# Scan pieces of four states by 32 channels, with dt and u copied out through memory

## What was changed

A unit is now four states of 32 channels: partition `32*r + q` holds state `4*g + r` of channel `32*b + q` of the block. `B` and `C` need one row for each group of 32 partitions, in four groups `g`. `dt` and `u` have to be repeated on the four groups of partitions: they are stored to memory and loaded back into two buffers each. The sum over states takes four matmuls in a row with a stacked 32 by 32 identity, each into its own 32 partitions of the bank. The rings and the places of the steps are moved to suit: most steps of the front come 8 units earlier (16 half units on VectorE), and the `hc` ring has eight places.

```diff
+DB = 32
+NB = P // DB
+NG = DS * DB // P
-NHC = 6
+NHC = 8
...
             def load_bc(g):
                 def step(s):
 
-                    wait(sp, hc_ready, s * UNITS - (UNITS - (JT - 1) * DS - 4 * (g + 1)))
-                    n = slice(4 * g, 4 * g + 4)
+                    wait(sp, hc_ready, s * UNITS - (UNITS - (JT - 1) * DS - NB * (g + 1)))
                     for dst, at in ((b_bc, 0), (c_bc, DS)):
-                        src = d["bc"][at + 4 * g:at + 4 * g + 4, :].unsqueeze(0).to_broadcast([P, 4, L])
-                        sp.dma_start(dst[:, n, :], src).then_inc(bc_loaded[g], 16)
+                        for r in range(NB):
+                            src = d["bc"][at + NB * g + r:at + NB * g + r + 1, :].to_broadcast([DB, L])
+                            sp.dma_start(dst[r * DB:(r + 1) * DB, g, :], src).then_inc(bc_loaded[g], 16)
+                return step
+
+            def store_ud(j):
+                def step(s):
+
+                    wait_both(sp, u_ready, JT * s + j + 1, ud_loaded[j % 2], 128 * (2 * (s - 1) + j // 2 + 1))
+                    sp.dma_start(d["ud"][0, j, :, :], dt[:, j, :]).then_inc(ud_stored[j], 16)
+                    sp.dma_start(d["ud"][1, j, :, :], u[:, j, :]).then_inc(ud_stored[j], 16)
+                return step
+
+            def load_ud(j):
+                def step(s):
+                    sp.wait_ge(ud_stored[j], 32 * (s + 1))
+
+                    wait_both(sp, exp_done, UNITS * s + (j - 1) * DS, bx_ready, PAIRS * s + (j - 1) * DS // 2)
+                    for dst, k in ((dt_rep, 0), (u_rep, 1)):
+                        for r in range(NB):
+                            sp.dma_start(dst[r * DB:(r + 1) * DB, j % 2, :, :],
+                                         d["ud"][k, j, :, :].rearrange("(b q) l -> q b l", q=DB)).then_inc(ud_loaded[j % 2], 16)
                 return step
...
-                    front={1: [next_x], 40: [first_only(store_rows)], 51: [store_bc], 55: [load_bc(0)], 56: [load_bc(1)], 60: [load_bc(2)], 62: [load_bc(3)]},
-                    gates={}, back={13: [load_res]}, tail={2: [store_x1]}, scan=lambda s, n: None, scans_over=load_w1)
+                    front={1: [next_x], 40: [first_only(store_rows)], 43: [store_bc], 53: [store_ud(0), store_ud(1), load_ud(0)], 55: [load_bc(0)], 56: [load_bc(1)], 58: [load_ud(1)], 60: [load_bc(2)], 62: [load_bc(3)]},
+                    gates={2: [store_ud(2)], 8: [store_ud(3)], 15: [load_ud(2)], 31: [load_ud(3)]}, back={13: [load_res]}, tail={2: [store_x1]}, scan=lambda s, n: None, scans_over=load_w1)
...
-                nc.gpsimd.tensor_tensor(bx[:, q % NBX, :, :], u[:, j, :].unsqueeze(1).to_broadcast([P, 2, L]),
-                                        b_bc[:, st:st + 2, :], ALU.mult).then_inc(bx_ready, 1)
+                nc.gpsimd.tensor_tensor(bx[:, q % NBX, :, :], u_rep[:, j % 2, b:b + 2, :],
+                                        b_bc[:, g, :].unsqueeze(1).to_broadcast([P, 2, L]), ALU.mult).then_inc(bx_ready, 1)
...
-                nc.scalar.activation(ss[k % NSS][:, :], dt[:, j, :], ACT.Exp, scale=a_neg[:, j, st:st + 1],
+                nc.scalar.activation(ss[k % NSS][:, :], dt_rep[:, j % 2, b, :], ACT.Exp, scale=a_neg[:, j, b, g:g + 1],
                                      bias=zero_bias[:, 0:1]).then_inc(exp_done, 1)
...
             def state_sum(s, k):
 
-                j, st = divmod(k, DS)
-                if st == 0:
+                j, g, b = k // DS, k % DS // NB, k % NB
+                if b < NB - 1:
+                    return
+                if g == 0:
                     wait(pe, y_read, JT * s + j)
                 pe.wait_ge(hc_ready, UNITS * s + k + 1)
-                nc.tensor.matmul(ysum[:, :], ident[:, :], hc[:, k % NHC, :], start=(st == 0),
-                                 stop=(st == DS - 1)).then_inc(y_summed, 1)
+                for i in range(NB):
+                    last = nc.tensor.matmul(ysum[i * DB:(i + 1) * DB, :], fold[:, :], hc[:, (k - b + i) % NHC, :],
+                                            start=(g == 0), stop=(g == NG - 1))
+                last.then_inc(y_summed, NB)
...
-                nc.vector.tensor_tensor(hc[:, k % NHC, :], ss[k % NSS][:, :], c_bc[:, k % DS, :],
+                nc.vector.tensor_tensor(hc[:, k % NHC, :], ss[k % NSS][:, :], c_bc[:, k % DS // NB, :],
                                         ALU.mult).then_inc(hc_ready, 1)
...
-                    front=spread((22, norm_x), (50, [first_only(row_parts)]), (65, conv(0)), (70, conv(1)), (78, conv(2)), (82, conv(3)), (111, [add_dt(0)]), (113, [add_dt(1)])),
-                    gates=spread((15, [add_dt(2)]), (19, [add_dt(3)]), (36, [read_y(0)]), (67, [read_y(1)]), (97, [read_y(2)])),
+                    front=spread((6, norm_x), (36, [first_only(row_parts)]), (49, conv(0)), (54, conv(1)), (62, conv(2)), (66, conv(3)), (95, [add_dt(0)]), (97, [add_dt(1)]), (126, [add_dt(2)])),
+                    gates=spread((3, [add_dt(3)]), (36, [read_y(0)]), (67, [read_y(1)]), (97, [read_y(2)])),
```

More of the change, by code:

```diff
@@ L60, in wait_apart, with wait_both @@
     wait(engine, sem, value)
+def wait_both(engine, sem1, value1, sem2, value2):
+    both = [(sem, v if isinstance(v, int) else engine.to_reg(v)) for sem, v in ((sem1, value1), (sem2, value2))]
+    for sem, v in both:
+        wait(engine, sem, v)
 def used_before(k, ring, total):
@@ L120, in scan_program @@
         ln1_b = sb("ln1_b", [P, FT])
-        a_neg = sb("a_neg", [P, JT, DS])
+        a_neg = sb("a_neg", [P, JT, NB, NG])
+        fold = sb("fold", [P, DB])
         f2_b = sb("f2_b", [1, DM])
@@ L138, in scan_program @@
         u = sb("u", [P, JT, L])
-        b_bc, c_bc = (keep["wide"][:, k * DS * L:(k + 1) * DS * L].rearrange("p (n l) -> p n l", n=DS) for k in range(2))
-        bx = sb("bx", [P, NBX, 2, L])
+        wide = keep["wide"]
+        b_bc = wide[:, 0:2048].rearrange("p (g l) -> p g l", g=NG)
+        c_bc = wide[:, 2048:4096].rearrange("p (g l) -> p g l", g=NG)
+        u_rep = wide[:, 4096:8192].rearrange("p (k b l) -> p k b l", k=2, b=NB)
+        dt_rep = wide[:, 8192:12288].rearrange("p (k b l) -> p k b l", k=2, b=NB)
+        bx = wide[:, 12288:12288 + NBX * 2 * L].rearrange("p (k i l) -> p k i l", k=NBX, i=2)
         hc = sb("hc", [P, NHC, L])
@@ L175, in scan_program @@
         slot_i = sb("slot_i", [P, 2, TT], U32)
-        flat_b = b_bc[:, :, :].rearrange("p n l -> p (n l)")
+        flat_b = wide[:, 0:8192]
         w_mod = flat_b[:, 0:FT * 6 * DM].rearrange("p (k n) -> p k n", k=FT)
@@ L185, in scan_program @@
         sgn8 = flat_b[0:B, 7168:7168 + 2 * DM].rearrange("p (k n) -> p k n", k=2)
-        flat_c = c_bc[:, :, :].rearrange("p n l -> p (n l)")
+        flat_c = wide[:, 8192:16384]
         pad_rows = flat_c[:, 0:ROWS // P * RW].rearrange("p (k n) -> p k n", k=ROWS // P)
@@ L201, in scan_program @@
         bc_stored = sem("bc_stored")
-        bc_loaded = [sem(f"bc_loaded{g}") for g in range(4)]
+        bc_loaded = [sem(f"bc_loaded{g}") for g in range(NG)]
+        ud_stored = [sem(f"ud_stored{j}") for j in range(JT)]
+        ud_loaded = [sem(f"ud_loaded{k}") for k in range(2)]
         x1_stored = sem("x1_stored")
@@ L271, in scan_program @@
         tap_own = sem("tap_own")
-        NW = 26
+        NW = 27
         block = ctx.enter_context(nc.Block())
@@ L329, in prelude @@
                     (dt_b[:, :], t["dt_b"]),
-                    (a_neg[:, :, :], t["A_log"].rearrange("(j p) n -> p j n", p=P)),
+                    (a_neg[:, :, :, :].rearrange("p j b g -> p (j b g)"), t["A_log"]),
+                    (fold[:, :], t["fold"]),
                     (d_skip[:, :], t["D"]),
@@ L435, in step @@
                     pool.wait_ge(dt_ready, s * JT + j + 1)
+                    wait(pool, ud_stored[j], 32 * s)
                     nc.gpsimd.tensor_tensor(u[:, j, :], dt[:, j, :], xs[:, s % 2, j, :], ALU.mult).then_inc(u_ready, 1)
@@ L484, in products @@
                     return
-                q, j, st = k // 2, k // DS, k % DS
-                if st == 0:
-                    pool.wait_ge(u_ready, JT * s + j + 1)
-                if j == 0 and st % 4 == 0:
-                    pool.wait_ge(bc_loaded[st // 4], 32 * (s + 1))
+                q, j, g, b = k // 2, k // DS, k % DS // NB, k % NB
+                if k % DS == 0:
+                    pool.wait_ge(ud_loaded[j % 2], 128 * (2 * s + j // 2 + 1))
+                if j == 0 and b == 0:
+                    pool.wait_ge(bc_loaded[g], 128 * (s + 1))
                 wait(pool, scan_done, UNITS * s + 2 * (used_before(q, NBX, PAIRS) + 1))
-                nc.gpsimd.tensor_tensor(bx[:, q % NBX, :, :], u[:, j, :].unsqueeze(1).to_broadcast([P, 2, L]),
-                                        b_bc[:, st:st + 2, :], ALU.mult).then_inc(bx_ready, 1)
+                nc.gpsimd.tensor_tensor(bx[:, q % NBX, :, :], u_rep[:, j % 2, b:b + 2, :],
```

(50 more changed lines are left out.)

## The program it belongs to

```python
dt = softplus(dt_r @ dt_proj + dt_b)              # [L, 512]
u  = dt * xs
for state n of 16:
    h[t] = exp(dt[t] * A[:, n]) * h[t-1] + u[t] * B[t, n]
    y[t] += h[t] * C[t, n]
y = (y + D * xs) * silu(z)
```

## Where the time went without the edit

| | |
|---|---|
| median of 3 runs | 2210.83 us |
| span of the profiled execution | 2207.3 us |
| PE busy | 1671.7 us (76%) |
| DVE (VectorE) busy | 1586.0 us (72%) |
| POOL (GpSimd) busy | 1114.8 us (51%) |
| ACT (ScalarE) busy | 815.2 us (37%) |
| DVE busy from 275 to 450 us | 161.09 of 175 us |
| PE busy from 275 to 450 us | 133.10 of 175 us, granted clock 0.81 |
| DVE busy from 1500 to 2207 us | 230.77 of 707 us |
| DMA, whole span | 145.34 MB, mean 66 GB/s |

### One profiled run, no edit

One profiled execution on the slowest core, in us unless ns is written; L12 is line 12 of the kernel. 1 busy time (PEld: TensorE's weight loads), 2 busy tenths in 40 slices (PEclk: granted clock), 3 DMA queues, 4 the chain that ended last, 5 costly groups with the idle time before them and its releaser, 6 DMA issues. The chain is left out here.

```text
span 2207.3 us, 25014 instructions
## 1 busy us (share of the span) xinstructions
PE 1671.7 (76%) x6298; PEld 993.1 (45%) x6299; DVE 1586.0 (72%) x2737; ACT 815.2 (37%) x1415; POOL 1114.8 (51%) x646
## 2 busy tenths in 40 slices
PE   4576787778678678677767867767179999999997
PEld 2122342333233234233323423325168888888886
DVE  3799999898899999989989999984423333333332
ACT  2445444344434434434442444431023233323332
POOL 0556546545554665565465566552334444444443
PEclk8688996797789889879978979978589999999999
DMA  3403002301400410130050022005172222222222
GB/s 98 163 0 152 30 0 95 111 5 39 152 20 1 156 55 0 77 117 17 1 191 19 0 103 99 0 0 201 48 210 46 50 48 50 45 50 48 50 46 38
DMA packets 62779, 145.34 MB, mean 66 GB/s; under 512 B 11526, under 2 KB 43680, under 8 KB 54392
## 3 DMA queue, kind: packets, MB, share of 16 engines
q1 hardware_dynamic: 42600, 108.20, 13.5%
q0 software_dynamic: 20112, 36.46, 7.9%
HBM read 121.85 MB, written 23.84 MB: 66 GB/s over the span
## 5 line engine op out<-in xcount | busy, mean ns | idle before, releaser
L801 PE MATMUL ysum<-hc,ident 128*128 128x512 f32 x1024 | 653.7, 753 | 331.4 <-DVE hc L1071 259.8
L492 POOL TENSOR_TENSOR bx<-u,wide 128x1024 f32<-128x1024 f32 x256 | 606.7, 2376 | 416.3 <-DVE ss L1063 415.8
L640 ACT ACTIVATE ss<-dt,zero_bias,a_neg 128x512 f32<-128x512 f32 x512 | 396.2, 780 | 697.2 <-DVE hc L1071 696.6
L1063 DVE TENSOR_TENSOR_SCAN ss<-ss,bx 128x512 f32<-128x512 f32 x512 | 625.4, 1222 | 26.3 <-ACT ss L640 21.9
L801 PEld LDWEIGHTS ysum<-hc,ident 128*128 128x128 f32 x1024 | 204.3, 229 | 688.4 <-DVE hc L1071 491.8
L1071 DVE TENSOR_TENSOR hc<-ss,wide 128x512 f32<-128x512 f32 x512 | 352.1, 688 | 12.4 <-DVE ss L1063 0.9
L1296 ACT ACTIVATE hidden<-up,b 128x128 f32<-128x128 f32 x568 | 177.9, 364 | 444.7 <-PE up L1320 444.4
L1320 PE MATMUL up<-rows_t,w 128*128 128x128 f32 x2272 | 275.8, 280 | 51.3 <-DVE w L1374 50.9
L1320 PEld LDWEIGHTS up<-rows_t,w 128*128 128x128 f32 x2272 | 263.0, 194 | 78.7 <-issue 78.6
L1333 PE MATMUL down<-w_all,hidden 128*128 x1136 | 256.9, 379 | 0.0
L1333 PEld LDWEIGHTS down<-w_all,hidden 128*128 128x128 f32 x1136 | 210.3, 190 | 25.7
(11 more groups left out here) (147 smaller groups left out, 1588.0 us busy)
## 6 DMA issues: line engine op xcount, KB each, us to landing
wide<-bc SPq DMA_DIRECT2D x64, 1024.0 KB, 6.3
rows<-region POOLq DMA_DIRECT2D x71, 129.0 KB, 3.3
wide<-in_w SPq DMA_DIRECT2D x8, 1024.0 KB, 14.4
w_all<-in_w SPq DMA_DIRECT2D x8, 1024.0 KB, 6.3
f<-in_x SPq DMA_DIRECT2D x8, 512.0 KB, 8.7
x<-in_x SPq DMA_DIRECT2D x8, 512.0 KB, 3.6
mod_row<-mod_rows SPq DMA_DIRECT2D x8, 512.0 KB, 4.3
out<-x SPq DMA_DIRECT2D x8, 512.0 KB, 9.5
```

The source lines that it names most:

```text
L492: nc.gpsimd.tensor_tensor(bx[:, q % NBX, :, :], u[:, j, :].unsqueeze(1).to_broadcast([P, 2, L]), b_bc[:, st:st + 2, :], ALU.mult).then_inc ...
L640: nc.scalar.activation(ss[k % NSS][:, :], dt[:, j, :], ACT.Exp, scale=a_neg[:, j, st:st + 1], bias=zero_bias[:, 0:1]).then_inc(exp_done, 1)
L801: nc.tensor.matmul(ysum[:, :], ident[:, :], hc[:, k % NHC, :], start=(st == 0), stop=(st == DS - 1)).then_inc(y_summed, 1)
L1063: nc.vector.tensor_tensor_scan(bank, bank, bx[:, (k // 2) % NBX, k % 2, :], 0.0, ALU.mult, ALU.add).then_inc(scan_done, 1)
```

## Expected

The prediction took VectorE to set the pace in the scan stage, its work unchanged. From 2211 us it added 12 for the round trip and 10 and 18 for x, less 15 from TensorE: 2236 us, range 2195 to 2270 us.

## On the chip

The edit cost 6.3% of the run time.

The changed kernel takes 2349.99 us (median of 4 runs, 2346.23 to 2354.2) against 2210.55 us before: 6.3% slower, ratio 1.0634 with a 95% interval of 1.0616 to 1.0651.

A forecast was written before the change was run, and what follows sets the result against it.

The forecast's parts named there:

- VectorE sets the pace and its work stays: Scan stage: 1222 ns scan and 688 ns product per unit, 977 us over 512 units, unchanged; only idle time can be won.
- The four matmuls of a group overlap: State sums on TensorE: four matmuls write separate bank quarters and may overlap, leaving a third or less of 653.7 us.
- The freed TensorE: VectorE's waits for results that TensorE feeds, the convolution's 14.6 us the largest: 15 us given back.
- The round trip: Ahead of the first product: dt and u stored, 2 MB loaded, B and C issued behind them; about 12 us, once.
- The load of x: Next sequence's x, last in SP's list, delays VectorE's earlier norm: 10 us in the first slot, about 3 in six later.
- the sum: Whole kernel: 2211 + 12 round trip + 10 and 18 for x - 15 from freed TensorE = 2236 us.
- The rival that was named: x lands in time, freed TensorE removes most VectorE waits: 40 us gained against 12 lost, 2183 us; chance of faster 0.26.

The follow-up runs named there:

- three repairs of the step lists: Changed kernel with silu over z ahead of silu over x, last feed-forward step at unit 38, residual copies at units 19 and 20: 2284.34 us, ratio 1.0321.

## Afterwards

### Why the prediction was wrong

The prediction was 2236 us, in a range of 2195 to 2270 us, slower by 1.1%. Measured were 2350 us, slower by 6.3%. The direction held, the size was off by a factor of five. Point by point:

- **VectorE sets the pace and its work stays, and so does the work of ScalarE and GpSimd.** Right for VectorE: its scan takes 1223 ns and its product 688 ns after the change, 1222 and 688 before. Not for ScalarE: it got 70 more table loads of 1283 ns each, which the forecast put at nothing (below).
- **The four matmuls of a group overlap and leave a third or less of the sums.** Right: 653.7 us of TensorE became 214.6 us. With the matrix widened to 128 columns, so that they can't overlap, the kernel took 2416.59 us, 67 us more.
- **The freed TensorE gives 15 us back.** Right in sign, too small by what the runs show: with the moved lists, taking the overlap away cost 32 us with one narrow sum behind each unit, and 67 us with groups of four full-width sums. In the time of the changed kernel the gain is hidden under larger losses. TensorE idled 661.8 us ahead of the sums, 331.4 us before, and the steps behind a late group came in bursts, at a granted clock of 0.69 in place of 0.82 from 275 to 800 us.
- **The round trip costs 12 us once.** Right in kind and near in size: the first scan starts at 84.47 instead of 69.20 us, 15.3 us.
- **The load of x costs 28 us, 10 in the first slot and 3 in each of six later ones.** Mechanism right, too large: VectorE waited 15.9 us for it, 5.9 us in the first slot and 10.0 us in three later ones. With three repairs of the step lists (told below), where less else is in the way, it is 27.3 us in seven waits.
- **The step that failed: the sum held only what the new data path adds.** The lists of steps had been moved as well, most of the front part up by 8 units, and only one of the moved steps, the norm behind the load of x, was followed up. The moved steps meet the back part of an earlier sequence, which had not moved, on TensorE and ScalarE, which work their lists in order. This term was left out, and it is the main cause: **with nothing but the lists of TensorE, ScalarE, VectorE and GpSimd put into the kernel before, it took 2337.32 us against 2211.16 us, 126 us of the 139 us.** VectorE then waited 104.9 us for the feed-forward product (29.3 us before) and 87.9 us for decays (21.9 us before), at a granted clock of 0.78 against 0.82 from 275 to 800 us.
- **What the lists do, as far as it was taken apart.** Moving the last step of the feed-forward product ahead of the dt projection gave 34 us back. Moving the silu over z ahead of the silu over x, which took 70 table loads of 1283 ns out of ScalarE's queue, gave 19 us. Both together, with the two residual copies moved behind the output projection that they wait for, gave 66 us. The copies weren't moved alone, so their 12 us may in part be a gain of the three together. The rest, some 60 us if the edits are worth as much in the old form, was not taken apart; that they too come from meetings of front and back steps is argued from the waits that are left, not shown.
- **The new form of the pieces, under the moved lists.** Between the kernel before with the moved lists and the changed kernel lie 13 us, a balance of larger terms. The copies through memory, with one narrow sum behind each unit that overlaps nothing, bring 2337.32 to 2382.14 us, 45 us more; the forecast's two costs, 12 us for the round trip and 28 us for the load of x, were 40 us. Groups of four that overlap then give 32 us back. Part of the 45 us is three waits of 6.4 to 6.6 us, 19.4 us in all (0.3 us with the lists alone), ahead of a sequence's first scan. In each, the DMA engines are full with the new loads and one packet of instructions comes 2.5 us before the scan starts; that the loads hold up instructions is likely, not shown.
- **What stays open.** The new data path wasn't run with the old places, or with places that suit it better, so what it costs with good lists isn't known. The three repairs brought the changed kernel to 2284.34 us, still 3.2% above the kernel before.

The rival that was named, most waits of VectorE gone and 2183 us, took the wrong side for the same reason: it asked what a freed TensorE gives, not what stands next to what in its queue. And the first theory after the result, that groups of four and the low clock were to blame, doesn't carry the loss. With one sum behind each unit the clock rose to 0.77 and the time to 2382.14 us, and full-width sums brought 0.79 and 2416.59 us. Both kernels gave TensorE its work back as well, so they don't price the clock by itself. But the moved lists in the kernel before lost 126 us at 0.78. In one wait of 11.03 us for the feed-forward product, up to 5 us can be the low clock's, by an estimate from durations at both levels.

### What to carry to other kernels

Where several sequences run interleaved from tables of steps, a shift of one part is a change by itself: lay the moved entries beside those that stayed, for every engine that works in order, and look for a step that waits for another engine standing ahead of one that a third engine needs. Test such a change in two kernels, the new data path with the old places where that can be done, and the new places with the old data path; here the second alone gave 126 of 139 us, and the first was not run. A table load written by hand serves only what comes behind it: when two activations with tables of their own swap places, count the table loads in the profile.

### What the runs showed of the hardware

- Four matmuls of 128 by 32 into the four quarters of one bank overlap: 512 of them took 214.6 us of TensorE, against 616.3 us for the same 512 when each stood alone behind its unit and 653.7 us for 512 of full width, and this at a lower clock.
- A TensorE that works less can be slower at what is left: after 9.00 us of idle time eight matmuls took 3.78 us, at a granted clock of 0.50, that took 1.99 us in the same sequence later, at 1.00, and the mean granted clock over 525 us fell from 0.82 to 0.69 with the sums' share. It rose to 0.77 and 0.79 when the sums were made serial again, and the time rose with it.
- A table load of 1283 ns in ScalarE's queue cost the kernel 0.27 us on average (19 us for 70 loads), as ScalarE had idle time to hide most of them. The Trainium skill (ScalarE: Activation LUTs, What ACT_TABLE_LOAD costs) adds about 1380 ns of drain to each load; here the load behind a silu, and the function behind the load, follow with no gap of that size (0.02 us before the load, 0.01 behind it), and the measurement decides:

```profile
1203.31 1.91 ACT L585 ACTIVATE zs<-zs 128x2048 f32<-128x2048 f32 x1
1205.24 1.28 ACT L679 ACT_TABLE_LOAD   x1
1206.53 0.78 ACT L679 ACTIVATE ss<-wide,zero_bias,a_neg 128x512 f32<-128x512 f32 x1
```

- Loads that fill the DMA engines coincide with late starts of VectorE: three times the first scan of a sequence started 5.1 to 5.2 us after their last input was ready, at a DMA share of 1.07 to 1.08, each 2.5 us after the only packet of the instruction queue in that time had begun. The link is argued from this coincidence, not tested.
